# Attention inputs loaded chunk by chunk, rows of ones by DMA, and row maxima placed by DMAs from GpSimd

### What does this kernel compute?

```python
scores = jnp.einsum('bhqd,bhkd->bhqk', Qr, Kr) * DH ** (-0.5)
causal = jnp.triu(jnp.ones((t, t), dtype=bool), 1)
scores = jnp.where(causal[None, None], neg, scores)
pattern = jax.nn.softmax(scores, axis=-1)
heads = jnp.einsum('bhqk,bhkd->bhqd', pattern, Vh)
```

### What was edited?

Keys are loaded by chunk for all groups, in step with the queries; the first two query chunks are issued by ScalarE. VectorE fills a small tile with ones, and four DMAs spread it over the rows of ones in K, in place of GpSimd's two memsets over 32 partitions each. GpSimd issues the DMAs of the row maxima, two per chunk in place of four. For the last group, whose chunks run from the longest to the shortest, the keys are loaded during the group before.

```diff
--- before.py
+++ after.py
@@ -608,12 +608,13 @@
             row_max = s.sb("row_max", [P, GROUP * TPC])
             rows_sb = s.sb("rows_sb", [GROUP * TPC, 2, P], F32R)
             recip = s.sb("recip", [P, 2, TPC, GROUP])
+            ones = s.sb("ones", [16, KP * T // 8], F32R)
             maxi = [s.ps(f"maxi{i}", [P, 2, CHUNK]) for i in range(2)]
             sT = [s.ps(f"sT{i}", [P, CHUNK]) for i in range(3)]
             o_acc = s.ps("o_acc", [P, CHUNK])
-            k_in = [s.sem(f"k_in{i}") for i in range(NCH + NGROUPS - 1)]
+            k_in = [[s.sem(f"k_in{i}_{c}") for c in range(NCH)] for i in range(2)]
             q_in, rows_in = [s.sem(f"q_in{i}") for i in range(NQ)], s.sem("rows_in")
-            ones_set, o_clear = s.sem("ones_set"), s.sem("o_clear")
+            ones_set, ones_in, o_clear = s.sem("ones_set"), s.sem("ones_in"), s.sem("o_clear")
             scores_ready, exp_done, pv_done = s.sem("scores_ready"), s.sem("exp_done"), s.sem("pv_done")
             filled, taken = s.sem("filled"), s.sem("taken")
             max_final, hi_done = s.sem("max_final"), s.sem("hi_done")
@@ -621,62 +622,71 @@
 
             with nc.Block() as block:
 
+                def load_k(eng, g, c):
+                    for half in range(2):
+                        for b, part in enumerate(K_PART):
+                            if MHA:
+                                src = k_dram[part].rearrange("(g p s d) t -> g s d p t", p=2, s=2, d=DH)[g, half]
+                            else:
+                                src = k_dram[part].rearrange("(g p d) t -> g d p t", p=1, d=DH)[g]
+                            row = half * 64 + b * DH
+                            eng.dma_start(K[row:row + DH, g % 2, :, c * CHUNK:(c + 1) * CHUNK].bitcast(F32),
+                                          src[:, :, c * CHUNK:(c + 1) * CHUNK]).then_inc(k_in[g % 2][c], 16)
+
+                def load_q(eng, n):
+                    g, c = chunks[n]
+                    for half in range(2):
+                        for b, part in enumerate(Q_PART):
+                            src = q_dram[part].rearrange("(g p s d) t -> g s d p t", p=2, s=2, d=DH)[g, half]
+                            row = half * 64 + b * DH
+                            eng.dma_start(Q[row:row + DH, n % NQ, :, :].bitcast(F32), src[:, :, c * CHUNK:(c + 1) * CHUNK]).then_inc(q_in[n % NQ], 16)
+
                 @block.sync
                 def _(sp):
-                    def load_k(g, start, count, arrived):
-                        for half in range(2):
-                            for b, part in enumerate(K_PART):
-                                if MHA:
-                                    src = k_dram[part].rearrange("(g p s d) t -> g s d p t", p=2, s=2, d=DH)[g, half]
-                                else:
-                                    src = k_dram[part].rearrange("(g p d) t -> g d p t", p=1, d=DH)[g]
-                                row = half * 64 + b * DH
-                                sp.dma_start(K[row:row + DH, g % 2, :, start:start + count].bitcast(F32),
-                                             src[:, :, start:start + count]).then_inc(arrived, 16)
-
-                    def load_q(n):
+                    def load(n):
                         g, c = chunks[n]
-                        for half in range(2):
-                            for b, part in enumerate(Q_PART):
-                                src = q_dram[part].rearrange("(g p s d) t -> g s d p t", p=2, s=2, d=DH)[g, half]
-                                row = half * 64 + b * DH
-                                sp.dma_start(Q[row:row + DH, n % NQ, :, :].bitcast(F32), src[:, :, c * CHUNK:(c + 1) * CHUNK]).then_inc(q_in[n % NQ], 16)
-
-                    def place_rows(n, slot):
-                        sp.wait_ge(taken, slot + 1)
-                        for half in range(2):
-                            for part in range(2):
-                                row = half * 64 + ROWS + part
-                                dst = Q[row:row + 1, n % NQ, :, :].rearrange("a p (j t) -> a (p j) t", j=TPC)
-                                sp.dma_start(dst.bitcast(F32), rows_sb[half * 8:half * 8 + 8, part, :].bitcast(F32)).then_inc(rows_in, 16)
-
-                    sp.wait_ge(ones_set, 2)
-                    for c in range(NCH):
-                        load_k(0, c * CHUNK, CHUNK, k_in[c])
-                        if c < NQ:
-                            load_q(c)
-                    load_k(1, 0, T, k_in[NCH])
+                        if n - NQ >= 0:
+                            sp.wait_ge(exp_done, GROUP * first_unit[n - NQ + 1])
+                        if g < NGROUPS - 1:
+                            if g >= 2:
+                                sp.wait_ge(exp_done, GROUP * first_unit[(g - 1) * NCH])
+                            load_k(sp, g, c)
+                        load_q(sp, n)
+
+                    load_k(sp, 0, 0)
+                    sp.wait_ge(ones_set, 1)
+                    for slot in range(2):
+                        for row in range(ROWS, ROWS_M):
+                            sp.dma_start(K[row:row + 65:64, slot, :, :].rearrange("a p (j t) -> a (p j) t", j=8 // KP).bitcast(F32),
+                                         ones[:, :].bitcast(F32)).then_inc(ones_in, 16)
+                    load_k(sp, 0, 1)
                     for s in steps:
                         if s.rows is not None:
-                            place_rows(s.rows, s.rows_slot)
+                            if s.rows + 2 < N:
+                                load(s.rows + 2)
                         if s.unit is not None:
-                            n = score_units[s.unit][0]
-                            if s.unit == first_unit[n] + 1 and n >= 1:
-                                g, c = chunks[n]
-                                if n % NCH == 0 and g + 1 < NGROUPS:
-                                    sp.wait_ge(exp_done, GROUP * first_unit[n])
-                                    load_k(g + 1, 0, T, k_in[NCH + g])
-                                if n - 1 + NQ < N:
-                                    sp.wait_ge(exp_done, GROUP * first_unit[n])
-                                    load_q(n - 1 + NQ)
+                            g, c = chunks[score_units[s.unit][0]]
+                            if g == NGROUPS - 2 and c and s.unit == first_unit[score_units[s.unit][0]] + 2:
+                                sp.wait_ge(exp_done, GROUP * first_unit[g * NCH])
+                                for there in range(c - 1, NCH if c == NCH - 2 else c):
+                                    if c < NCH - 1:
+                                        load_k(sp, g + 1, there)
 
                 @block.gpsimd
                 def _(pool):
-                    for half in range(2):
-                        nc.gpsimd.memset(K[half * 64 + 32:half * 64 + 64, :, :, :].bitcast(F32), 1.0).then_inc(ones_set, 1)
+                    for s in steps:
+                        if s.rows is not None:
+                            n = s.rows
+                            pool.wait_ge(taken, s.rows_slot + 1)
+                            for part in range(2):
+                                row = ROWS + part
+                                dst = Q[row:row + 65:64, n % NQ, :, :].rearrange("a p (j t) -> a (p j) t", j=TPC)
+                                pool.dma_start(dst.bitcast(F32), rows_sb[:, part, :].bitcast(F32)).then_inc(rows_in, 16)
 
                 @block.scalar
                 def _(act):
+                    load_q(act, 0)
+                    load_q(act, 1)
                     for s in steps:
                         if s.copied is not None:
                             n = s.copied
@@ -696,6 +706,7 @@
 
                 @block.vector
                 def _(dve):
+                    nc.vector.memset(ones[:, :].bitcast(F32), 1.0).then_inc(ones_set, 1)
                     nc.vector.memset(o_acc[:, :], 0.0).then_inc(o_clear, 1)
                     ring = 0
 
@@ -719,7 +730,7 @@
                             n = s.rows
                             dve.wait_ge(filled, ring + 1)
                             if n:
-                                dve.wait_ge(rows_in, n * 64)
+                                dve.wait_ge(rows_in, n * 32)
                             tile = maxi[ring % 2][0:GROUP * TPC, 0, 0:P]
                             nc.vector.tensor_copy(rows_sb[:, 0, :], tile).then_inc(hi_done, 1)
                             dve.wait_ge(hi_done, n + 1)
@@ -749,7 +760,8 @@
                             if m == first_unit[n] and p == 0:
                                 pe.wait_ge(q_in[n % NQ], (n // NQ + 1) * 16 * n_qdma)
                                 c = chunks[n][1]
-                                pe.wait_ge(k_in[c if g == 0 else NCH + g - 1], 16 * n_kdma)
+                                for k in range(c + 1) if g == NGROUPS - 1 else (c,):
+                                    pe.wait_ge(k_in[g % 2][k], 16 * n_kdma * (g // 2 + 1))
```

(4 more changed lines are left out.)

### What does the profiler show before the change?

One profiled execution on the slowest core, in us unless ns is written; L12 is line 12 of the kernel. 1 busy time (PEld: TensorE's weight loads), 2 busy tenths in 40 slices (PEclk: granted clock), 3 DMA queues, 4 the chain that ended last, 5 costly groups with the idle time before them and its releaser, 6 DMA issues. The chain is left out here.

```text
span 4582.3 us, 99730 instructions
## 1 busy us (share of the span) xinstructions
PE 4230.0 (92%) x41582; PEld 2384.6 (52%) x41582; DVE 3214.1 (70%) x3526; ACT 2758.0 (60%) x5362; POOL 492.3 (11%) x354
## 2 busy tenths in 40 slices
PE   6559998999999999585999999999999989999999
PEld 4423444444444444462444444444444478888887
DVE  6458997997999992474899899899999242222233
ACT  2214886887888887221488788788888733333322
POOL 4500000000000000250000000000000013333332
PEclk8857999999999999785699999999999979999999
DMA  4330002002000000432000100100000020000001
GB/s 151 109 68 8 9 9 39 12 6 40 12 9 9 5 6 2 164 122 53 8 9 9 26 12 6 29 10 9 9 5 6 5 59 13 11 13 11 17 26 44
DMA packets 85440, 133.79 MB, mean 29 GB/s; under 512 B 13665, under 2 KB 49377, under 8 KB 84194
## 3 DMA queue, kind: packets, MB, share of 16 engines
q1 hardware_dynamic: 85058, 128.26, 10.9%
HBM read 87.31 MB, written 39.85 MB: 28 GB/s over the span
## 5 line engine op out<-in xcount | busy, mean ns | idle before, releaser
L695 ACT ACTIVATE att_prob<-att_sT 128x512 f32<-128x512 f32 (+3 forms) x4608 | 2327.5, 560 | 891.1 <-PE att_sT L780 546.6
L708 DVE TENSOR_REDUCE att_part_max<-att_maxi 128x2 f32<-128x1024 f32 (+3 forms) x2304 | 2580.1, 1136 | 389.9 <-PE att_maxi L771 268.5
L809 PE MATMUL att_o_acc<-att_prob,store 128*17 128x256 f32 (+1 forms) x17408 | 1363.5, 387 | 12.4 <-issue 9.7
L757 PE MATMUL att_maxi<-att_K,att_Q 48*128 48x512 f32 (+3 forms) x4608 | 1157.2, 503 | 101.6 <-DMA att_Q<-q_dram 72.1
L794 PE MATMUL att_sT<-att_Q,att_K 50*128 50x512 f32 (+3 forms) x4608 | 982.0, 400 | 73.1 <-DMA att_Q<-att_rows_sb 71.7
L757 PEld LDWEIGHTS att_maxi<-att_K,att_Q 48*128 48x128 f32 x4608 | 451.9, 193 | 1022.3 <-issue 733.7
L794 PEld LDWEIGHTS att_sT<-att_Q,att_K 50*128 50x128 f32 x4608 | 632.0, 192 | 161.7 <-DMA att_Q<-att_rows_sb 72.7
L809 PEld LDWEIGHTS att_o_acc<-att_prob,store 128*17 128x17 f32 x17408 | 317.6, 98 | 441.8 <-issue 230.2
L1201 DVE TENSOR_TENSOR moe_h<-moe_gated,moe_ps 128x512 f32<-128x512 f32 x192 | 132.2, 689 | 571.9 <-ACT moe_gated L1164 571.0
L881 POOL COPY out_As<-tok_a 128x1024 f32 x16 | 16.5, 1040 | 3246.9 <-PEq L938 3216.1
L1164 ACT ACTIVATE moe_gated<-moe_ps 128x512 f32<-128x512 f32 x192 | 114.6, 597 | 396.7 <-PE moe_ps L1232 396.7
(11 more groups left out here) (134 smaller groups left out, 2853.4 us busy)
## 6 DMA issues: line engine op xcount, KB each, us to landing
att_Q<-q_dram SPq DMA_DIRECT2D x384, 64.0 KB, 2.4
q_dram<-qkv_parts SPq DMA_DIRECT2D x32, 512.0 KB, 3.2
att_K<-k_dram SPq DMA_DIRECT2D x18, 512.0 KB, 16.8
k_dram<-qkv_parts SPq DMA_DIRECT2D x16, 512.0 KB, 2.7
moe_raw<-w_all SPq DMA_DIRECT2D x24, 288.0 KB, 2.8
att_K<-k_dram SPq DMA_DIRECT2D x18, 256.0 KB, 9.2
qkv_xb<-x SPq DMA_DIRECT2D x8, 512.0 KB, 4.1
qkv_cos<-rope SPq DMA_DIRECT2D x8, 512.0 KB, 4.4
```

What stands on the lines that cost most here:

```text
L695: nc.scalar.activation(prob[:, u % NPROB, h, off:CHUNK], sT[q % 3][:, off:CHUNK], ACT.Exp, scale=DH ** -0.5).then_inc(exp_done, 1)
L708: nc.vector.reduce_max(part_max[n % 2][:, :, p, j, sb], tile[:, :, 0:width], AX.X).then_inc(taken, 1)
L757: mm = nc.tensor.matmul(maxi[ring % 2][:, half, 0:width], Q[rows, n % NQ, p, j * P:(j + 1) * P], K[rows, g % 2, p % KP, sb * CHUNK:sb * CH ...
L809: mm = nc.tensor.matmul(o_acc[32 * h:32 * h + DH + 1, a:b], V[:, kb, g * GROUP + h if MHA else g, :], prob[:, u % NPROB, h, a:b], start=u ...
```

### What were the times without the change?

| what | before |
|---|---|
| median of 3 runs | 4582.71 us |
| profiled execution | 4584.04 us, span 4582.3 us |
| TensorE (PE) busy | 4230.0 us, 92% |
| VectorE (DVE) busy | 3214.1 us, 70% |
| ScalarE (ACT) busy | 2758.0 us, 60% |
| GpSimd (POOL) busy | 492.3 us, 11% |
| mean granted TensorE clock | 0.926 |
| query loads, 64 KB each, issue to landing | 2.4 us median |
| key loads of one chunk, 64 KB each, issue to landing | 2.4 us median |
| key loads of a whole group, 512 KB each, issue to landing | 16.8 us median |

### Did it help?

The kernel now needs 3.2% less time.

The changed kernel takes 4441.14 us, the median of four runs (4438.6 to 4445.36), against 4583.0 us before (here the median of four runs): a ratio of 0.9684, with a 95% interval of 0.9661 to 0.9706. That is 142 us less. The profiled execution took 4443.59 us, with a span of 4441.8 us and a mean granted TensorE clock of 0.939.

The account below looks back on a forecast made before the run. TensorE was taken to bound each attention once under way, with gains at the two starts: 47 us plus nearly all of 71.7, together 119, plus 6 us of clock, giving 4458 us against 4583.0 before, range 4425 to 4486.

Parts of the forecast that it names:

- The first wait: TensorE's wait for first keys and queries at both attention starts, 72.1 us in all: 30.7 and 16.4 us gained, 47 together.
- The 7 us of handing over: At each attention's start, about 7 us of handing over between stages stays, part of the 12.5 us left.
- The 5.5 us: At each attention's start, some 5.5 us from the loads' start to the first matmul, with 2.4 us to landing.
- The second wait: TensorE's wait for the first row maxima at both attention starts: nearly all of its 71.7 us goes.
- The change can do little once an attention is under way: Within each attention after its start: TensorE, busy 19.90 of 20 us at full clock, leaves little to gain.
- loads by chunk cost nothing: In the steady state, key loads by chunk cost nothing that TensorE sees.
- the term of 6 us: Clock at half early, full only near 430 us: closing the gaps may bring full clock forward, estimated at 6 us.
- The rival: GpSimd's row DMAs delay every chunk's scores: over 2 us for each of 64 eats the gain; slower, chance 0.05.

### Why was the prediction right, and where it was not?

**The direction and the range were right.** The forecast was 4458 us, in a range of 4425 to 4486; measured were 4441 us. The main cause is the one that it gave, TensorE's idle time at the start of each attention, which fell from 143.8 to 35.3 us (108.5 us of the 142). A second cause was missed, and two of the sizes were off.

**The first wait: right cause, gain put too high.** The forecast had GpSimd's memsets in front of the loads (27.4 us in the first attention). It left 12.5 us of wait at each start, 7 us for handing over between stages and 5.5 us from the issue of the loads to the first matmul, a gain of 47 us. Left were 15.3 and 14.7 us for the queries, and 5.2 us for the second key chunk: a gain of 36.8 us. The 7 us of handing over were right (the first loads are issued at 189.93 us, TensorE has been idle since 182.9). The 5.5 us were 8.3 in the first attention and 6.7 in the second. The forecast took one queue's landing time, 2.4 us, for two queues at once; ScalarE's query loads landed in 4.1 us (median of both attentions; 5.6 us for the twelve of the first, with the DMA engines 0.90 busy at 136 GB/s). The Trainium skill says in "DMA: Bandwidth & Descriptors", section "Issuing engines are not separate DMA queues", that DMAs from several engines share the same 16 DMA engines and that issuing side by side saves only the time of issuing; the trace agrees, with 4.1 us beside 2.4. The DMAs of ones also stand ahead of the second key chunk, for which TensorE waits 5.24 us; no term of the sum held that. With the memsets put back alone this second wait is gone, but the kernel took 4485.5 us, 44 us more, and TensorE waited 30.0 us longer for its first loads.

**The second wait: right, to the microsecond.** All 71.7 us for the first row maxima went. The forecast named both reasons, their place behind SyncE's loads and the large loads themselves. It called the eighteen loads ahead of them large; by the program twelve of these, in the first attention, are chunk loads of 64 KB and six are large. The runs show that either remedy is enough. With GpSimd issuing these DMAs as the only change the kernel gained 66 us; with the loading by chunk as the only change (ScalarE still issuing the first two query chunks), the row maxima on SyncE, it gained 101 us; in neither does TensorE wait for them. (Only where the quicker start and GpSimd's issuing stayed and whole groups were loaded again did 5.4 us of this wait appear, in the second chunk.) GpSimd's part of the change adds nothing beside the other: with it taken back, the time was 4436.9 us against 4441.1.

**"The change can do little once an attention is under way": the step that failed.** The forecast said this because TensorE was busy 19.90 of 20 us in the one stretch that it read there, 430 to 450 us, in which no group was being loaded. It put the gain there at nothing, and added that loads by chunk cost nothing. The second half was true; the first was not. The load of a whole group's keys (six DMAs, 3 MB in all in the first attention and half of that in the second) had stopped TensorE each time it went beside full work: 26.4 us of idle time that the profile puts down to no semaphore ("issue"), with half-clock stretches behind it, and 45 us between the two traces at four places (18.7, 11.4, 9.9 and 5.1 us). The sum of waits by named releasers did not hold it. Where the changed kernel loads whole groups again, it takes 4481.5 us, 40 us more, and 25.9 us of these idle times are back; cut in DMAs of 64 KB, the same bytes in one go cost nothing (4436.3 us).

What TensorE lacked there was, by what the traces show, its own instructions. In the 28 us from a whole load on, one packet of the instruction queue q8 came through, against three in 26 us with the cut loads. In the kernel before, TensorE starts 258 matmuls and weight loads (median) between two packets of this queue. All 19 such idle times of its matmuls, in the profiles of three kernels with whole-group loads (the kernel before, the same with GpSimd issuing the row DMAs, and the changed kernel with whole groups loaded again), end 1.1 to 1.9 us after such a packet has come through. In the kernel before, packets were through at 742.3 and 755.9 us, and TensorE went on at 744.21 and 757.31 us, after 7.04 and 4.95 us. The link rests on these times; the profile names no releaser for the waits. The Trainium skill, in "Runtime: NRT & Kernel Launch", section "Instruction fetch mechanics", has each engine fetch its instructions in blocks of 16 KiB through a DMA queue, a cost that it calls mostly hidden. The blocks agree (4.80 MB in 293 packets, 16.4 KB each); that they are hidden holds for the changed kernel, and not behind whole-group loads.

**The clock: the term of 6 us was too simple.** In the first attention the clock is back nearly as much earlier as the work is, so that the 66.7 us gained by the first scores are 67.2 at the twelfth chunk: nothing extra. In the second attention some 3 us come on top. At the end of the first attention the changed kernel then lost 17.6 us, which the forecast had not foreseen. Stretches of that part, two before and then one after (us, busy us of PE, PEld, DVE, ACT and POOL, granted clock, DMA share, GB/s):

```profile
1787.00:1810.00 23.00, 22.82 (x255) 9.22 (x254) 0.26 (x1) 19.91 (x44) 0.00 (x0) 1.00 0.01 1
...
1817.00:1827.00 10.00, 10.00 (x70) 2.71 (x70) 0.00 (x0) 5.99 (x13) 0.00 (x0) 0.50 0.01 2
```

```profile
1690.00:1760.00 70.00, 69.28 (x530) 22.86 (x529) 1.37 (x4) 39.34 (x82) 0.00 (x0) 0.51 0.00 1
```

The clock stands at half for nearly 70 us, with TensorE as busy ahead of the fall (34.54 of 35 us) as at the same place before. The kernel before falls too, but later and for 17 us. In the changed kernel with whole groups loaded in cut pieces, which does the same work here at the same time, the clock was 1.00 in the 40 us from 1692 us on; with the row maxima on SyncE alone it stood at half for 58 us from 1693 us on. So the loss is no fixed price of the change. What brings it in one execution and not in another stays open.

**The sum.** Measured by the same points of the work: 66.7 us up to the first scores of attention 1 and 43.4 us from the output projection to the first scores of attention 2 (forecast for both 119, without the clock); 45 us at the groups' whole loads (forecast 0); some 3 us of clock (forecast 6); and 17.6 us lost at the end of the first attention. Together 140.5 us in the profiled executions. The forecast came within 17 us because a gain that it had missed and a loss that it had not foreseen partly cancel. That is luck: without the loss the time would have been some 4424 us (an estimate, 4441 less 17.6), just under its range.

**The rival** was that each row DMA from GpSimd takes over 2 us longer and every chunk's scores wait. These DMAs are issued in 0.56 us each and land in 1.8 us (median), and TensorE waited for none of the 64 chunks' row maxima.

### What carries over to other kernels?

Read the waits that no semaphore explains beside the DMA share: idle time called "issue" inside a stretch with the DMA engines over 0.9 busy pointed here at large loads in the way of the instructions, and it is missing from any list of waits by releaser. A large load that is not urgent is better cut, here into DMAs that were issued no faster than they landed; the total of the bytes was not the trouble (whether the smaller packets or the shorter queue helped, no run separates). One stretch of full work does not show that a steady state has nothing to gain: read one with a large load in it too. When a change has several parts, ask which of them alone removes the wait: here the queue of its own and the smaller loads both removed the wait for the row maxima, and only the smaller loads removed the stalls as well.

### What did the runs show of the hardware?

- With six key loads of 512 KB the packets took 96.3% of the DMA engines' time in 28 us, and with the same amount in pieces of 64 KB 47.7% in 26 us. The page of the Trainium skill "DMA: Bandwidth & Descriptors", section "Bandwidth", advises batching to 1 MiB and more, from loads to 128 partitions. These go to 16, and here the larger DMAs brought no bandwidth (116 and 124 GB/s), and landings behind them went from 2.5 to 23.4 us for the queries and from 2.9 to 10.6 us for GpSimd's row maxima.
- SyncE issued a 64 KB DMA in some 0.46 us (six in 2.76 us, about 140 GB/s), and these landed as fast as they were issued, in some 2.5 us (median) even in a row of 48.
- TensorE's "issue" waits beside large loads, 19 in three profiled executions, each ended 1.1 to 1.9 us after a packet of 16,384 bytes of the instruction queue q8 had come through; TensorE starts some 256 to 258 matmuls and weight loads (median) between two such packets.
- The granted clock fell to half for 68 us in the middle of dense work, after 1326 us with a mean clock of 1.00. At the same part of the work, behind the last row maxima of the first attention, it fell for 58 us in one of the other seven profiled executions, for 14 to 27 us in three, and not at all in three.
